# Eight of a pair's twenty probability blocks turned by VectorE and laid out by transfers, in a fused attention and mixture-of-experts block

## The chip, the cores and the metric
The kernel runs on one core of one Trainium2 chip. The metric is the time of one execution on the device in microseconds (us); lower is better. Engine names in the rows: PE is TensorE (PEld its weight loads), DVE is VectorE, ACT is ScalarE, POOL is GpSimd, SP is the engine whose queue issues the transfers (SPq).

## What is computed
Eight batch rows of 512 tokens with 128 features, all in float32. A first half is causal attention with 16 heads of 64 features, between a modulated layer norm and a gated residual; a second half applies four rounds of a mixture of four experts. Cut to what matters:

```
h = layernorm(x) * (1 + ca) + sa
q, k, v = h @ Q_w + Q_b, h @ K_w + K_b, h @ V_w + V_b       # 16 heads of 64
scores = softmax(where(causal, -1e5, q k^T / 8))            # 512 x 512 per head
x = x + ga * ((scores @ v) @ O_w + O_b)
h = layernorm(x) * (1 + cb) + sb
for r in range(4):                                          # 4 experts, the best 2 of each token
    cw = top-2 softmax of h @ Wg[r] + bg[r]
    h = h + sum_e cw[e] * (gelu(h @ W1[e] + b1[e]) @ W2[e] + b2[e])
x = x + gb * h
```

## The kernel before
**Order.** Every engine has its own instruction list, written out by hand. The attention half walks over slots: a batch row b has 8 slots s, one for each pair of heads. In slot s the same code serves several pairs: the scores of the next pair (`scored`), the transposes of pair s, the values of pair s-1 (`weighted`), the output projection of pair s-2 (`projected`), and the q, k and v of later pairs (`ITEMS`). The table `ORDER` gives for each engine the order of these parts within a slot. Semaphores are counted in absolute numbers (`after(engine, semaphore, count)`).

**A pair's path.** TensorE computes scores of four token tiles of 128 rows and up to 512 keys, for both heads (`scores`), into banks 0 to 3, 5 and 6. VectorE copies them out with the mask and takes the minimum (`minima`, line 832); ScalarE takes the exponential and its sum into `prob` (`exps`, 693); VectorE inverts the sums (`inverse`, 845), GpSimd multiplies them in (`normalise`, 1163). Because of the mask a head has ten blocks of 128x128 that aren't zero, a pair twenty. The values product needs them turned: TensorE transposes each against the identity (`turn`, 509) into banks 4, 5 and 6. A group (`CHUNKS`) is 4 or 3 blocks; per head ScalarE copies one group of four (`turned`, 704) and VectorE two of three (`turned`, 839) to `pt`. Then `values` (491) multiplies `pt` with `v_sb` in 16 matmuls into bank 4. ScalarE takes that to `att` (699), GpSimd splits it in two parts (1170, 1172), and TensorE projects it with three matmuls (419 to 421) into bank 7, added up over the row's pairs.

**What hangs on banks.** The first scores of a slot go to banks 5 and 6, so they wait until VectorE has copied the last turned groups out (`dve_pt`). The q and k products go to banks 0 and 1 behind the minima of tile 0.

**Work once a row.** In slot 2 the finished projection of the row before is turned (526) and added to x (line 875), which must be done before bank 7 takes the next row's first projection. In slot 3 VectorE takes moments of two rows (850, 855), in slot 4 it normalises two rows (863, eight instructions), in slots 4 and 5 TensorE turns the results (534).

**Transfers.** SP loads everything at the start: weights, biases, x, then the expert weights, and as the last the gate biases `bg_sb` in four transfers that copy one row of DRAM to 128 partitions. In attention SP issues nothing. In the second half it sends small expert weights through DRAM to all partitions (391 to 395) and stores finished rows (400). The second half and its end (`expert`, `shares`, `add`, `finish`, `result`) handle two rows at a time; at the very end the last expert's product, its share, GpSimd's addition to `cur`, the gate (`fin`), four transposes, the residual and the store follow each other.

Of the kernel before, what the change touches and what calls it, by code (L numbers as in the profile page):

```python
# [7 lines left out]
F32 = mybir.dt.float32  # L8
# [3 lines left out]
P = 128  # L12
# [10 lines left out]
def adaln_block(nc, ins, out):  # L23
# [65 lines left out]
    with ExitStack() as whole:  # L89
        def sb(ctx, name, shape, dt=F32):  # L90
            return ctx.enter_context(nc.sbuf_tensor(name, shape, dt))

        def sem(name):
            return whole.enter_context(nc.semaphore(name))
# [55 lines left out]
        with ExitStack() as ctx:  # L150
            for n in ("wq", "wk", "wv"):
                w_hi[n] = sb(ctx, n + "_hi", [P, H * DH], F32R)
                w_lo[n] = sb(ctx, n + "_lo", [P, H * DH], F32R)
            v_sb = [sb(ctx, f"v_sb{i}", [P, TILES, H // 2 * DH]) for i in range(2)]
            prob = sb(ctx, "prob", [P, 4, P_COLS])
            neg_s = [sb(ctx, f"neg_s{i}", [P, 2, (i + 1) * P]) for i in range(TILES)]
            pt = [sb(ctx, f"pt{i}", [P, PT_COLS]) for i in range(4)]
# [24 lines left out]
            ga_neg = cur_all[:, 1856:1856 + 2 * B]  # L182
# [11 lines left out]
        dve_wlo = sem("dve_wlo")  # L194
        pool_wlo = sem("pool_wlo")

        pe_item = {n: sem("pe_" + n) for n in ("q", "k", "v", "h", "h2")}
# [57 lines left out]
        def projected(b, s):  # L255

            return (b, s - 2) if s >= 2 else (b - 1, PAIRS + s - 2)

        def tile_count(b, pair, i, h):
# [60 lines left out]
        dve_fin = sem("dve_fin")  # L320
        dve_res = sem("dve_res")

        pool_cur = sem("pool_cur")
# [12 lines left out]

        GATE = 14
        LAST = UNITS - 1

# [17 lines left out]
        def _(sp):  # L357
# [26 lines left out]


            out_v = out.rearrange("b (t p) d -> b p t d", p=P)

# [23 lines left out]
            loops(sp, body)  # L411
            store(1, PAIRED - 1)
            sp.wait_ge(stored, 16 * B)


        @block.tensor
        def _(pe):
# [38 lines left out]
            def scores(b, s, i):  # L456
                row, pair = scored(b, s)
                if i == 1:
                    after(pe, act_item["q"], nth("q", pair, row))
                    after(pe, dve_item["k"], nth("k", pair, row))  # L460
                    if there(b):
                        after(pe, dve_pt, (b * PAIRS + s) * 4)
                if i == 3:
# [9 lines left out]
                for h in range(2):  # L473
                    half = slice(DH * h, DH * (h + 1))
                    nc.tensor.matmul(ps[bank + h][:, col:col + (i + 1) * P], q_sb[pair % 2][half, tok], k_sb[pair % 2][half, keys],  # L475
                                     start=True, stop=True).then_inc(pe_s, 1)

            def values(b, s):
                row, pair = weighted(b, s)
                if pair % (PAIRS // 2) == 0:  # L480
                    after(pe, act_item["v"], nth("v", TILES * (pair * 2 // PAIRS) + TILES - 1, row))
                if there(b):
                    after(pe, act_pt, b * H + 2 * s + 2)
                else:
                    after(pe, act_att, row * PAIRS + pair)
                after(pe, dve_pt, (row * PAIRS + pair) * 4 + 4)
                for j in range(TILES):
                    for h in range(2):
                        head = pair * 2 + h
                        v = slice(head % (H // 2) * DH, (head % (H // 2) + 1) * DH)  # L490
                        last = nc.tensor.matmul(ps[4][h * DH:(h + 1) * DH, j * P:S], v_sb[head * 2 // H][:, j, v],  # L491
                                                pt[head % 4][:, PT_OFF[j]:PT_OFF[j] + S - j * P],
                                                start=(j == 0), stop=(j == TILES - 1))
                last.then_inc(pe_pv, 1)

            def turn(b, u, c):
                if u % 2 == 0 and c == 0:
                    after(pe, pool_prob, (b * PAIRS + u // 2) * 2 + 2)
                    after(pe, act_att, b * PAIRS + u // 2 - 1)
                elif c == 0:  # L500
                    after(pe, act_pt, b * H + u)
                elif u % 2:
                    after(pe, dve_pt, (b * H + u - 1) * 2 + c)
                elif there(scored(b, u // 2)[0]):

                    after(pe, dve_min, tile_count(*scored(b, u // 2), 1, c - 1) + 1)
                for z, (i, j) in enumerate(CHUNKS[c][0]):
# [29 lines left out]
            def step(b, s):  # L537
                for part, i in ORDER["pe"]:
                    if part == "scores" and there(scored(b, s)[0]):
                        scores(b, s, i)  # L540
                    if part == "turn" and there(b):
                        turn(b, 2 * s + i // 3, i % 3)
                        if s == 2 and i == 2 and there(b - 1):
                            turn_gated(b - 1)
# [108 lines left out]
            loops(pe, body)  # L653
            expert(LAST, PAIRED * R - 1)
            finish(1, PAIRED - 1)


        @block.scalar
        def _(act):
# [41 lines left out]

            def turned(b, u):
                after(act, pe_t, (b * H + u) * 3 + 1)
                nc.scalar.copy(pt[u % 4][:, 0:S], ps[4][:, :]).then_inc(act_pt, 1)  # L704

            def step(b, s):
                for part, i in ORDER["act"]:
# [4 lines left out]
                    if part == "turn" and there(b):  # L712
                        turned(b, 2 * s + i // 3)
                    if part == "values" and there(weighted(b, s)[0]):
# [94 lines left out]
        def _(dve):  # L809
# [24 lines left out]

            def turned(b, u, c):
                after(dve, pe_t, (b * H + u) * 3 + c + 1)
                dve.sem_inc(dve_waited, 1)
                dst, width = CHUNKS[c][1], len(CHUNKS[c][0]) * P
                nc.vector.tensor_copy(pt[u % 4][:, dst:dst + width], ps[4 + c][:, 0:width]).then_inc(dve_pt, 1)  # L839

# [60 lines left out]
            def step(b, s):  # L901
                for part, i in ORDER["dve"]:
                    if part == "scores" and there(scored(b, s)[0]):
                        minima(*scored(b, s), i)
                    if part == "turn" and there(b):
                        turned(b, 2 * s + i // 3, i % 3)
                    if part == "inverse" and there(scored(b, s)[0]):
# [220 lines left out]
            shares(UNITS - 2, PAIRED * R - 1)  # L1128
            shares(UNITS - 1, PAIRED * R - 1)
            finish(1, PAIRED - 1)  # L1130
            result(1, PAIRED - 1)


        @block.gpsimd
        def _(pool):
# [144 lines left out]
            add(UNITS - 2, PAIRED * R - 1)  # L1280
            add(UNITS - 1, PAIRED * R - 1)

# [20 lines left out]
```

## Time and profile before

| | |
|---|---|
| time, median of 3 runs | 1406.48 us (1406.46 to 1406.63) |
| the profiled execution's own time | 1406.45 us |
| its span | 1404.5 us |
| attention half | about 26 to 665 us |
| TensorE busy | 1372.5 us, 98% |
| ScalarE, VectorE, GpSimd busy | 1067.7, 1025.4, 653.6 us |

The span is what the profile records between its first and last instruction; the difference to the execution's own time lies outside of it. Busy times of the engines lie beside each other. A matmul's duration overlaps with the next one's, so the distance from start to start is what a matmul costs; the chain of waits counts in such distances.

### The profile page before, as it was taken

The page shows a single profiled execution, that of the slowest core. Times are in us where ns is not written, and L with a number is a line of the kernel's source. Part 1 is how long each engine was busy: PE and PEld are TensorE (multiplying, and loading weights), DVE is VectorE, ACT ScalarE, POOL GpSimd, SP SyncE. Part 2 cuts the span into 40 slices and gives each one's busy share as a digit, 9 for nine tenths or more (in the row PEclk, how much of TensorE's full clock was granted, in tenths as well). Part 3 has the DMA queues.
Part 4 walks back from the last instruction along what each step waited for, and adds up shares of the span by engine and source line. Part 5 has one row for each costly group of instructions (what it writes and reads, how often), then busy time and mean ns, then how long its engine had stood idle before and what let it go on. Part 6 is the DMA issues. An engine that isn't in the chain of part 4 may idle for free.

```text
span 1404.5 us, 27659 instructions
## 1 busy us (share of the span) xinstructions
PE 1372.5 (98%) x7374; PEld 1032.7 (74%) x7374; DVE 1025.4 (73%) x2934; ACT 1067.7 (76%) x2438; POOL 653.6 (47%) x892
## 2 busy tenths in 40 slices
PE   6999999999999999998899999999999999999998
PEld 4666676666666666664688888788888888888886
DVE  5768778686777768674877777777777777777776
ACT  5777777767777777774777888778887887888786
POOL 4666656666666656665433333333323333333332
PEclk9999999999999999999899999999999999999999
DMA  7000000000000000000010102111111101121011
GB/s 192 3 1 2 1 1 0 1 0 1 0 0 1 0 1 0 1 1 1 31 61 31 60 32 69 39 60 53 38 68 38 60 30 60 43 63 61 30 61 46
DMA packets 37923, 43.60 MB, mean 31 GB/s; under 512 B 13717, under 2 KB 19402, under 8 KB 37834
## 3 DMA queue, kind: packets, MB, share of 16 engines
q1 hardware_dynamic: 37690, 42.29, 9.5%
q14 instruction: 66, 0.54, 0.1%
q8 instruction: 23, 0.38, 0.1%
q10 hardware_dynamic: 144, 0.39, 0.1%
HBM read 40.31 MB, written 2.36 MB: 30 GB/s over the span
## 4 chain that ended last, share of the span: by engine, by line
PE 91%; DVE 4%; ACT 2%; issue 1%; POOL 1%; SPq 1%; DMA 0%; DVEq 0%; POOLq 0%; ACTq 0%
PE bank L475 11%; PE bank L509 10%; PE bank L491 9%; PE bank L596 8%; PE bank L613 8%; PE bank L598 8%; PE bank L611 8%; PE bank L612 8%; PE bank L597 8%; PE bank L419 4%; PE bank L421 4%; PE bank L420 4%; DVE norm L863 1%; DVE hid_lo L1017 1%; ACT prob L693 1%
## 5 line engine op out<-in xcount | busy, mean ns | idle before, releaser
L1017 DVE TENSOR_TENSOR hid_lo<-bank,hid_hi 128x512 fp32r<-128x512 f32 x512 | 344.7, 689 | 161.0 <-ACT hid_hi L754 157.0
L749 ACT ACTIVATE bank<-bank,biasT 128x512 f32<-128x512 f32 x512 | 342.5, 669 | 110.1 <-PE bank L598 107.3
L1227 POOL TENSOR_TENSOR cur<-cur,share 128x512 f32<-128x512 f32 x128 | 165.4, 1292 | 487.9 <-DVE share L1025 477.4
L1163 POOL TENSOR_SCALAR prob<-prob,rinv 128x256 f32<-128x256 f32 (+3 forms) x512 | 262.2, 533 | 197.0 <-DVE rinv L845 197.0
L832 DVE CUSTOM_DVE_ANT_0 neg_s<-bank,mask 128x256 f32<-128x256 f32 (+3 forms) x512 | 224.6, 487 | 136.6 <-PE bank L475 131.4
L693 ACT ACTIVATE prob<-neg_s,negmax 128x256 f32<-128x256 f32 (+3 forms) x512 | 282.6, 555 | 38.2 <-DVE negmax L832 38.1
L754 ACT CAST hid_hi<-bank 128x512 fp32r<-128x512 f32 x512 | 295.3, 614 | 0.0
L596 PE MATMUL bank<-cur_hi,w_hi 128*128 128x512 f32 x512 | 202.8, 396 | 4.1 <-DVE hid_lo L1017 3.7
L597 PE MATMUL bank<-cur_lo,w_hi 128*128 128x512 f32 x512 | 200.7, 392 | 0.0
L598 PE MATMUL bank<-cur_hi,w_lo 128*128 128x512 f32 x512 | 200.7, 392 | 0.0
L613 PE MATMUL bank<-hid_hi,w_lo 128*128 128x512 f32 x512 | 199.4, 389 | 0.0
L611 PE MATMUL bank<-hid_hi,w_hi 128*128 128x512 f32 x512 | 199.3, 389 | 0.0
L612 PE MATMUL bank<-hid_lo,w_hi 128*128 128x512 f32 x512 | 199.2, 389 | 0.0
L509 PEld LDWEIGHTS bank<-ident,prob 128*128 128x128 f32 x1280 | 142.6, 141 | 58.7 <-issue 37.2
L509 PE MATMUL bank<-ident,prob 128*128 128x128 f32 x1280 | 164.5, 275 | 1.7 <-POOL prob L1163 1.7
L475 PE MATMUL bank<-k_sb,q_sb 64*128 64x256 f32 (+3 forms) x1024 | 155.5, 443 | 2.8 <-ACT q_sb L675 2.3
L839 DVE COPY pt<-bank 128x384 f32<-128x384 f32 x256 | 135.9, 552 | 27.5 <-PE bank L509 26.7
L491 PE MATMUL bank<-pt,v_sb 128*64 128x512 f32 (+3 forms) x1024 | 153.4, 442 | 0.3 <-ACT pt L704 0.3
L491 PEld LDWEIGHTS bank<-pt,v_sb 128*64 128x64 f32 x1024 | 68.2, 137 | 92.3 <-issue 80.1
L596 PEld LDWEIGHTS bank<-cur_hi,w_hi 128*128 128x128 f32 x512 | 96.8, 189 | 29.4 <-DVE hid_lo L1017 6.2
L699 ACT ACTIVATE att<-bank,biasT 128x512 f32<-128x512 f32 x64 | 44.0, 687 | 95.4 <-PE bank L491 95.4
L598 PEld LDWEIGHTS bank<-cur_hi,w_lo 128*128 128x128 f32 x512 | 97.0, 189 | 21.1
(137 smaller groups left out, 1950.1 us busy)
## 6 DMA issues: line engine op xcount, KB each, us to landing
cwb<-expert_weights SPq DMA_DIRECT2D x128, 256.0 KB, 3.7
expert_weights<-cwT SPq DMA_DIRECT2D x128, 2.0 KB
out_x<-x_sb SPq DMA_DIRECT2D x8, 256.0 KB, 2.3
w_raw<-in_L_ffn_W SPq DMA_DIRECT2D x1, 1024.0 KB, 12.8
prob<-in_L_attn_Q_w SPq DMA_DIRECT2D x1, 512.0 KB, 5.8
prob<-in_L_attn_K_w SPq DMA_DIRECT2D x1, 512.0 KB, 7.4
prob<-in_L_attn_V_w SPq DMA_DIRECT2D x1, 512.0 KB, 4.2
prob<-in_L_attn_O_w SPq DMA_DIRECT2D x1, 512.0 KB, 6.3
```

The costliest lines, as they stand in the source:

```text
L475: nc.tensor.matmul(ps[bank + h][:, col:col + (i + 1) * P], q_sb[pair % 2][half, tok], k_sb[pair % 2][half, keys], start=True, stop=True).t ...
L491: last = nc.tensor.matmul(ps[4][h * DH:(h + 1) * DH, j * P:S], v_sb[head * 2 // H][:, j, v], pt[head % 4][:, PT_OFF[j]:PT_OFF[j] + S - j * P],
L509: last = nc.tensor.transpose(ps[4 + c][:, z * P:(z + 1) * P], prob[:, u % 4, col:col + P], ident[:, :])
L596: nc.tensor.matmul(ps[c][:, :], w1_hi[:, e, w], cur_hi[k][:, :], start=True, stop=False)
L597: nc.tensor.matmul(ps[c][:, :], w1_hi[:, e, w], cur_lo[k][:, :], start=False, stop=False)
L598: nc.tensor.matmul(ps[c][:, :], w1_lo[:, e, w], cur_hi[k][:, :], start=False, stop=True).then_inc(pe_hid, 1)
L611: last = nc.tensor.matmul(y[:, :], w2_hi[:, e, c, :], hid_hi[n % 2][:, c, :], start=(c == 0), stop=False)
L612: last = nc.tensor.matmul(y[:, :], w2_hi[:, e, c, :], hid_lo[n % 2][:, c, :], start=False, stop=False)
L613: last = nc.tensor.matmul(y[:, :], w2_lo[:, e, c, :], hid_hi[n % 2][:, c, :], start=False, stop=(c == FC - 1))
L693: nc.scalar.activation(prob[:, head % 4, w], neg_s[i][:, h, :], ACT.Exp, scale=-1.0, bias=negmax[:, h, i:i + 1], accum_out=sums[:, head % ...
L749: nc.scalar.activation(ps[c][:, :], ps[c][:, :], ACT.Gelu_apprx_tanh, bias=biasT[:, b1:b1 + 1]).then_inc(act_hid, 1)
L1017: nc.vector.tensor_tensor(hid_lo[n % 2][:, c, :], ps[c][:, :], hid_hi[n % 2][:, c, :].bitcast(F32), ALU.subtract).then_inc(dve_lo, 1)
```

## The change
Per pair, the four blocks of column 0 of each head (keys 0 to 127), eight in all, no longer go through TensorE. VectorE turns each of their 32x32 squares with two block transposes (`turn_blocks`) and writes them to `blocks`, sorted by the partition group that a square belongs to. A transposed 128x128 block still needs its squares moved between groups of 32 partitions; for this SP stores `blocks` (512 KB) to DRAM, waits, and loads it back in four transfers (`blocks_step`), each for 32 partitions of `pt0`, in pieces of 1 KB. `blocks` is single, the DRAM tensor and `pt0` are double. The other twelve blocks go through TensorE in one run of three groups of four; ScalarE copies the first group and VectorE the other two, of 512 columns each. `values` reads column 0 from `pt0` as a four-dimensional pattern of 32 neighbouring columns, and waits for `blocks_in`. The orders within a slot change on TensorE, ScalarE and VectorE.

At the end of the kernel the last expert's product, share, gate and residual are done in two halves of 256 columns; the last addition on GpSimd is folded into VectorE's gate instruction, and the row is stored in two transfers.

```diff
-    PT_COLS = 1280
-    CHUNKS = [
-        ([(i, 0) for i in range(4)], 0),
-        ([(i, 1) for i in range(1, 4)], 512),
-        ([(2, 2), (3, 2), (3, 3)], 896),
-    ]
+    PT_COLS = 768
+    TURNED = [(h, i, j) for h in range(2) for i, j in ((1, 1), (2, 1), (3, 1), (2, 2), (3, 2), (3, 3))]
+    BLOCKS = 2 * TILES * P
...
-        "pe": [("scores", 1), ("scores", 2), ("scores", 0), ("scores", 3), ("turn", 0), ("turn", 1), ("turn", 2),
-               ("items", 0), ("turn", 3), ("turn", 4), ("turn", 5), ("rows", 1), ("project", 0), ("items", 1),
-               ("rows", 0), ("values", 0)],
-        "act": [("scores", 1), ("turn", 0), ("scores", 2), ("scores", 0), ("turn", 3), ("scores", 3), ("items", 0),
-                ("items", 1), ("rows", 0), ("values", 0)],
-        "dve": [("rows", 0), ("scores", 1), ("scores", 2), ("scores", 0), ("turn", 1), ("turn", 2), ("scores", 3),
-                ("inverse", 0), ("rows", 1), ("turn", 4), ("rows", 3), ("items", 0), ("turn", 5), ("inverse", 1),
-                ("rows", 2)],
+               ("items", 0), ("project", 0), ("rows", 1), ("items", 1), ("values", 0), ("rows", 0)],
+        "act": [("scores", 1), ("scores", 2), ("scores", 0), ("turn", 0), ("items", 0), ("scores", 3), ("items", 1),
+                ("values", 0), ("rows", 0)],
+        "dve": [("rows", 0), ("scores", 1), ("scores", 2), ("scores", 0), ("scores", 3), ("blocks", 0), ("rows", 1),
+                ("inverse", 0), ("items", 0), ("turn", 1), ("turn", 2), ("inverse", 1), ("rows", 2), ("rows", 3)],
...
+            def blocks_step(b, s):
+                sp.wait_ge(dve_blocks, b * PAIRS + s + 1)
+                sp.sem_inc(sp_waited, 1)
+                after(sp, blocks_in, (b * PAIRS + s - 1) * 64)
+                sp.dma_start(blocks_dram[s % 2], blocks[:, :]).then_inc(blocks_out, 16)
+                sp.wait_ge(blocks_out, (b * PAIRS + s) * 16 + 16)
+                sp.sem_inc(sp_waited, 1)
+                after(sp, pe_pv, b * PAIRS + s - 1)
+                for j in range(4):
+                    sp.dma_start(pt0[32 * j:32 * j + 32, s % 2, :, :],
+                                 blocks_dram[s % 2].rearrange("(i a) (j x) -> j a i x", i=4, j=4)[j]).then_inc(blocks_in, 16)
...
-                        after(pe, dve_pt, (b * PAIRS + s) * 4)
+                        after(pe, dve_pt, (b * PAIRS + s) * 2)
...
+            def weights_of(pair, h, j):
+                if j == 0:
+                    return pt0[:, pair % 2, :, :].rearrange("p i (h t x) -> p h t i x", h=2, t=TILES)[:, h, :, :, :]
+                start = (2 * pair + h) % 4 * PT_COLS + PT_OFF[j] - S
+                return pt[:, start:start + S - j * P]
...
+                after(pe, blocks_in, (row * PAIRS + pair) * 64 + 64)
...
+                for z, (h, i, j) in enumerate(TURNED[4 * g:4 * g + 4]):
                     col = P_OFF[i] + j * P
-                    last = nc.tensor.transpose(ps[4 + c][:, z * P:(z + 1) * P], prob[:, u % 4, col:col + P], ident[:, :])
+                    last = nc.tensor.transpose(ps[4 + g][:, z * P:(z + 1) * P], prob[:, (2 * s + h) % 4, col:col + P], ident[:, :])
...
+            def turn_blocks(b, s):
+                after(dve, pool_prob, (b * PAIRS + s) * 2 + 2)
+                after(dve, blocks_out, (b * PAIRS + s) * 16)
+                dve.sem_inc(dve_waited, 1)
+                pair = prob[:, 2 * s % 4:2 * s % 4 + 2, :]
+                turned_to = blocks[:, :].rearrange("p (j h t x) -> p h t j x", j=4, h=2, t=TILES)
+                nc.vector.transpose(turned_to[:, :, 0:2, :, :], pair[:, :, 0:2 * P].rearrange("p h (t j x) -> p h t j x", t=2, j=4))
+                nc.vector.transpose(turned_to[:, :, 2:4, :, :], pair[:, :, P_OFF[2]:P_OFF[2] + 6 * P]
+                                    .rearrange("p h (t j x) -> p h t j x", t=2, x=32)[:, :, :, 0:4, :]
+                                    ).then_inc(dve_blocks, 1)
...
-            expert(LAST, PAIRED * R - 1)
-            finish(1, PAIRED - 1)
+            n, e, q = LAST, LAST % E, PAIRED * R - 1
+            pe.wait_ge(dve_share, q * UNITS + n - 1)
+            pe.wait_ge(dve_lo, q * (UNITS * FC) + n * FC + FC)
+            for half in range(2):
+                y, cols = ps[5 + half][:, 0:HALF], slice(half * HALF, (half + 1) * HALF)
...
-            add(UNITS - 1, PAIRED * R - 1)
```

## Rows read from the trace of the kernel before

**Rows 1.** The page: busy us (share of the span) and instructions of each engine.
```profile
PE 1372.5 (98%) x7374; PEld 1032.7 (74%) x7374; DVE 1025.4 (73%) x2934; ACT 1067.7 (76%) x2438; POOL 653.6 (47%) x892
```
**Rows 2.** Busy us by stretch: slot 4 of a row, and eight slots' sum.
```profile
302.54:312.85 10.31, 10.23 (x69) 6.97 (x68) 9.13 (x32) 7.36 (x22) 4.27 (x7) 1.00 0.00 0
...
sum 79.87, PE 79.79 PEld 54.26 DVE 59.21 ACT 59.16 POOL 51.06; mean PE 9.97 PEld 6.78 DVE 7.40 ACT 7.39 POOL 6.38
```
**Rows 3.** Chain of waits in slot 2: start us, us, what.
```profile
282.34 2.36 PE bank L475 x16
284.70 1.24 PE bank L509 x10
285.94 0.44 PE bank L526 x4
...
287.76 1.09 PE bank L509 x10
288.85 0.43 PE bank L419
...
290.45 2.30 PE bank L491 x16
```
**Rows 4.** VectorE in order of time, slots 2 to 4: start us, us, instruction.
```profile
290.39 0.87 DVE L850 BATCH_NORM_STATS2 bn<-x_sb 128x6 f32 x4
...
293.77 0.42 DVE L832 CUSTOM_DVE_ANT_0 neg_s<-bank,mask 128x256 f32<-128x256 f32 x1
...
308.21 3.00 DVE L863 TENSOR_SCALAR norm<-x_sb,mv,rstd 128x128 f32 x8
```
**Rows 5.** VectorE's groups by form, whole span: count, busy us, mean ns.
```profile
L972 DVE STREAM_TRANSPOSE turned_logit<-bank 32x128 f32<-32x128 f32 x128 | 39.7, 310 | 1.3
L1013 DVE STREAM_TRANSPOSE cwT<-cw 128x32 f32<-128x32 f32 x32 | 6.8, 212 | 3.9
```
**Rows 6.** VectorE in order of time in slot 7, whose scores start at 332.86.
```profile
333.75 0.42 DVE L832 CUSTOM_DVE_ANT_0 neg_s<-bank,mask 128x256 f32<-128x256 f32 x1 [3.61 <-PE bank L475]
...
336.00 0.08 DVE L832 DVE_READ_ACCUMULATOR2_ANT negmax<- 128x1 f32 x1
...
337.29 0.68 DVE L832 CUSTOM_DVE_ANT_0 neg_s<-bank,mask 128x512 f32<-128x512 f32 x1
...
337.90 0.69 DVE L832 CUSTOM_DVE_ANT_0 neg_s<-bank,mask 128x512 f32<-128x512 f32 x1
...
339.31 0.74 DVE L816 TENSOR_SCALAR k_sb<-bank,biasT 128x512 f32<-128x512 f32 x1
```
**Rows 7.** Transfers, whole span: count, size of each, median us from issue to landing.
```profile
cwb<-expert_weights SPq DMA_DIRECT2D x128, 256.0 KB, 3.7
...
out_x<-x_sb SPq DMA_DIRECT2D x8, 256.0 KB, 2.3
...
prob<-in_L_attn_K_w SPq DMA_DIRECT2D x1, 512.0 KB, 7.4
```
**Rows 8.** SP's queue in order of time: start us, us of issuing.
```profile
24.48 3.39 SPq L383 DMA_DIRECT2D bg_sb<-in_L_ffn_bg  x4
...
710.31 1.75 SPq L395 DMA_DIRECT2D cwb<-expert_weights  x4
```
**Rows 9.** By stretch near the start; last columns PE clock, DMA share, GB/s.
```profile
22.00:24.00 2.00, 1.46 (x6) 1.22 (x7) 2.00 (x11) 2.00 (x9) 0.00 (x0) 1.00 1.06 369
...
44.00:46.00 2.00, 2.00 (x15) 0.99 (x12) 1.76 (x9) 1.16 (x5) 1.92 (x3) 1.00 0.07 13
46.00:48.00 2.00, 2.00 (x15) 1.78 (x14) 1.73 (x9) 1.68 (x5) 0.24 (x1) 1.00 0.00 0
```
**Rows 10.** TensorE in order of time: values of the first and last pair, last scores.
```profile
40.96 2.38 PE L491 MATMUL bank<-pt,v_sb 128*64 128x512 f32 x16
...
641.57 2.43 PE L475 MATMUL bank<-k_sb,q_sb 64*128 64x256 f32 x16
...
661.55 3.78 PE L491 MATMUL bank<-pt,v_sb 128*64 128x512 f32 x16
```

More of the change, by code:

```diff
@@ L156, in adaln_block @@
             neg_s = [sb(ctx, f"neg_s{i}", [P, 2, (i + 1) * P]) for i in range(TILES)]
-            pt = [sb(ctx, f"pt{i}", [P, PT_COLS]) for i in range(4)]
+            pt = sb(ctx, "pt", [P, 4 * PT_COLS])
+            pt0 = sb(ctx, "pt0", [P, 2, 4, BLOCKS // 4])
+            blocks = sb(ctx, "blocks", [P, BLOCKS])
             q_sb = [sb(ctx, f"q_sb{i}", [P, S]) for i in range(2)]
@@ L383, in _ @@
                 sp.dma_start(bg_sb[:, :, t, :], bg_d.partition_broadcast(P)).then_inc(ld_ffn, 16)
+            def blocks_step(b, s):
[9 more added lines that the diff above has]
+                                 blocks_dram[s % 2].rearrange("(i a) (j x) -> j a i x", i=4, j=4)[j]).then_inc(blocks_in, 16)
+            for s in range(PAIRS):
+                blocks_step(0, s)
+            with sp.Fori(1, B) as b:
+                for s in range(PAIRS):
+                    blocks_step(b, s)
             out_v = out.rearrange("b (t p) d -> b p t d", p=P)
@@ L411, in _ @@
             loops(sp, body)
-            store(1, PAIRED - 1)
-            sp.wait_ge(stored, 16 * B)
+            for half in range(2):
+                sp.wait_ge(dve_res, B + half)
+                sp.dma_start(out_v[B - 1, :, 2 * half:2 * half + 2, :],
+                             x_sb[:, (B - 1) * S + half * HALF:(B - 1) * S + (half + 1) * HALF].rearrange("p (t d) -> p t d", d=D)
+                             ).then_inc(stored, 16)
+            sp.wait_ge(stored, 16 * (B + 1))
         @block.tensor
@@ L653, in _ @@
             loops(pe, body)
-            expert(LAST, PAIRED * R - 1)
-            finish(1, PAIRED - 1)
+            n, e, q = LAST, LAST % E, PAIRED * R - 1
+            pe.wait_ge(dve_share, q * UNITS + n - 1)
+            pe.wait_ge(dve_lo, q * (UNITS * FC) + n * FC + FC)
+            for half in range(2):
+                y, cols = ps[5 + half][:, 0:HALF], slice(half * HALF, (half + 1) * HALF)
+                for c in range(FC):
+                    last = nc.tensor.matmul(y, w2_hi[:, e, c, :], hid_hi[n % 2][:, c, cols], start=(c == 0), stop=False)
+                    last = nc.tensor.matmul(y, w2_hi[:, e, c, :], hid_lo[n % 2][:, c, cols], start=False, stop=False)
+                    last = nc.tensor.matmul(y, w2_lo[:, e, c, :], hid_hi[n % 2][:, c, cols], start=False, stop=(c == FC - 1))
+                last.then_inc(pe_y, 1)
+            pe.wait_ge(dve_res, B - 1)
+            for half in range(2):
+                pe.wait_ge(dve_fin, B + half)
+                for t in range(2):
+                    tok = slice((2 * half + t) * P, (2 * half + t + 1) * P)
+                    last = nc.tensor.transpose(ps[7 if half == 0 else 4][:, t * P:(t + 1) * P], fin[1][:, tok], ident[:, :])
+                last.then_inc(pe_fin, 1)
         @block.scalar
@@ L905, in step @@
                     if part == "turn" and there(b):
-                        turned(b, 2 * s + i // 3, i % 3)
+                        turned(b, s, i)
+                    if part == "blocks" and there(b):
+                        turn_blocks(b, s)
                     if part == "inverse" and there(scored(b, s)[0]):
@@ L1128, in _ @@
             shares(UNITS - 2, PAIRED * R - 1)
-            shares(UNITS - 1, PAIRED * R - 1)
-            finish(1, PAIRED - 1)
-            result(1, PAIRED - 1)
+            added = (PAIRED * R) * UNITS - 1
+            scale = modT[:, 5, B - 1:B]
+            dve.wait_ge(pool_cur, added)
+            dve.wait_ge(cw_in[1][E - 1], PAIRED * R * 16)
+            nc.vector.tensor_scalar(fin[1][:, :], cur[1][:, :], scale, None, ALU.mult).then_inc(dve_last, 1)
+            for half in range(2):
+                cols = slice(half * HALF, (half + 1) * HALF)
+                dve.wait_ge(pe_y, added + 1 + half)
+                nc.vector.scalar_tensor_tensor(out=share[1][:, cols], in0=ps[5 + half][:, 0:HALF], scalar=biasT[:, B2 + E - 1:B2 + E],
+                                               in1=cwb[1][:, E - 1, cols], op0=ALU.add, op1=ALU.mult).then_inc(dve_share, 1)
+                dve.wait_ge(dve_last, 1)
+                dve.wait_ge(dve_share, added + 1 + half)
+                nc.vector.scalar_tensor_tensor(out=fin[1][:, cols], in0=share[1][:, cols], scalar=scale, in1=fin[1][:, cols],
+                                               op0=ALU.mult, op1=ALU.add).then_inc(dve_fin, 1)
+            for half in range(2):
+                dve.wait_ge(pe_fin, B + half)
+                xr = x_sb[:, (B - 1) * S + half * HALF:(B - 1) * S + (half + 1) * HALF]
+                nc.vector.tensor_tensor(xr, ps[7 if half == 0 else 4][:, 0:HALF], xr, ALU.add).then_inc(dve_res, 1)
         @block.gpsimd
```

58 lines of the change are left out of this document (35 added, 23 removed).

## The prediction
> **What bounds the kernel now.** First the busy table and the slices: TensorE is busy 98% of the span, in the attention half (slices 2 to 18) as in the feed-forward half [rows 1]. Then one batch row of the attention (eight slots, one head pair each) cut at the starts of the score matmuls: 79.87 us, TensorE busy 79.79; VectorE has 59.2, ScalarE 59.2, GpSimd 51.1 [rows 2]. The chain of waits in it is TensorE work almost throughout: scores 2.36 us, ten transposes 1.24, q and k (six matmuls of 0.23) 1.39, ten more transposes 1.09, project and v 1.39, values 2.30: 9.78 us [rows 2, 3]. So time taken from TensorE shows, as long as the others keep up in a shorter slot. Two slots already lean on VectorE: in slot 2 the project waits some 0.2 us for the residual add (0.43 against 0.23), and slot 4 carries eight normalising instructions of 3.00 us together [rows 3, 4].
>
> **The change part by part.** All offsets below are from S, the start of a slot's score matmuls.
>
> TensorE loses 8 of 20 transposes a slot. Ten cost 1.09 to 1.24; I take 0.109 each for those that go, 0.87 us a slot (at 0.124 it would be 1.0). A plain slot becomes 8.91. Over the row that is 6.96 us, over the 62 slots up to the last scores 54, if nothing else comes late. Work ahead of values in a slot is then 2.36 + 1.46 (12 transposes) + 1.39 + 1.39 = 6.60.
>
> The first values matmul of a head now streams 512 columns in 32-column pieces of pt0. No row has such a moving operand. Lower bound 0 (it has as many columns as before). Upper bound: these columns at half rate, 512 of 1280 columns of 2.30 us, +0.92 a slot. I take 0, nearest to the existing contiguous rows; the pieces are still runs of 32 neighbours.
>
> VectorE loses four 384-wide copies, gets two 512-wide ones (0.60 from start to start, as the 512-wide minimum), and two block transposes of 128x512. These are bounded by 0.60 each (like a copy) and by twice my value. A 32x128 transpose has 310 ns, a 128x32 one 212 [rows 5]: 98 ns for 96 columns, so 212 + 480 x 1.02 = 0.70 each, 1.42 together with a start gap. The new VectorE slot, with pitches from [rows 6]: minima start at S+0.89; tiles 1, 2 and 0 are through at +3.14; tile 3 (2 x 0.61) +4.42; blocks +5.84; reciprocal +5.96; k 0.66, +6.62; two turned copies +7.82. The next scores wait for both copies, thus 7.86 against TensorE's 8.91: covered by 1.05 us in a plain slot.
>
> Slot 2: the residual add (512 wide, 0.66 like k) is now behind the blocks and ends at +6.51. The project needs it; TensorE is there at 2.36+1.46+0.44+1.39 = 5.65. The wait is 0.9 instead of 0.2: -0.7. Slot 3: both moment groups (3.4 us from 290.39 to the next minima) [rows 4] shift the minima by 0.8, within the cover. Slot 4: the 3.00 us of normalising stand between blocks and k, so VectorE ends at 7.86+2.99 = 10.85, against TensorE's 10.31-0.87-0.08 = 9.36: -1.5, partly paid for by the 0.08 stall that goes. So the full row is 79.87-6.96+0.7+1.41 = 75.0 us, a gain of 4.85. Rows 1 to 6: 29.1. Row 0 from slot 2 on: 5.2, less 0.4 in slot 4. Row 7 up to slot 6: 5.2-0.7 = 4.5. Sum 38.4.
>
> ScalarE loses one copy (0.58) of 7.3 us, and q goes ahead of the 512-wide exponentials: hidden in 8.9. GpSimd gets the first reciprocal at +5.96 and the second at about +8.0; its two groups of about 2.05 end at +10.2, 1.3 us after the next S. The transposes want them at +2.36 and the block transposes at +4.4: covered. If that cover went, each us would show on TensorE.
>
> The transfers: 0.5 MB out, wait, four reads of 128 KB in, all from SP's queue, which otherwise has no work in attention. Out: 256 KB stored took 2.3 us; the engines moved 369 GB/s when full, so 256 KB more is 0.7: 3.0 [rows 7, 9]. In: four issues take 1.75 [rows 8], the last starts at 1.32; a landing of 3.0, between 2.3 and the 3.7 of four 256 KB ones. Round trip L = 0.1+3.0+0.1+1.32+3.0 = 7.5; with some margin for the receipt 7.9. Bounds 2.3+0.2+1.32+2.3 = 6.1 and 7.4 (a 512 KB load) +0.2+1.32+4.4 = 13.3. There is time from blocks (+5.84) to values in the next slot, 8.91-5.84+6.60 = 9.7 us (9.1 behind slot 3). Covered by about 1.5 us. In the loop over two slots, blocks to values to next scores to blocks, two slots cost L+8.1 once L is over this.
> The Trainium skill, "DMA: Bandwidth & Descriptors", section "Anatomy of one DMA", gives 2.0 us and bytes at 436 GB/s for a DMA on its GpSimd path, and warns that a receipt from HBM can be surprisingly slow; by it, as an estimate, out is 3.2 us and L 7.1. The 2.3 us of the 256 KB store lies near that formula's 2.6; the warning would be the round-trip rival below. No number here rests on it.
>
> Start: the small bias loads. SP issues four bg_sb loads until 27.9 [rows 8]. Long behind that the DMA share is still 0.07 in 44 to 46 us, about one engine of sixteen, and only then 0.00 [rows 9]. I assume that the first block store (VectorE done about 31.6) is spread over all engines of the same queue, and that its piece on that engine stands behind these loads. So it ends near 46.5, the reads at 51.0, and the first values start there instead of at 40.96 [rows 10]. TensorE will have stood still for 11 us; behind such an idle time, at the end of the attention, values took 3.78 us against 2.30 [rows 3, 10], and the scores behind lose another 1. So slot 2 begins 10.0+1.5+1.0 = 12.5 us later than before. This is paid once. If the store isn't held, that start is 0.7 earlier than before.
>
> Drain: the last pair's blocks end at S+10.07+1.42 = 11.5, with L 19.4; before, its values began at 661.55-641.57 = 20.0 [rows 10]. The pair before it: blocks 5.84+7.9 = 13.74, where TensorE came to its values at about 13.55. Loss 0.2.
>
> End: the last expert by halves drops GpSimd's last add and halves share, fin, result and store; but the second multiply now waits for all four hid_lo where before it began with the first. Between 0 and 2 us gained: I take 1.3. The feed-forward half else is untouched.
>
> Sum: 38.4-12.5-0.2+1.3 = 27.0. The span 1404.5 becomes 1377.5. The profiled execution took 1406.45, 1.95 beyond its span, and is 0.03 under the median: 1379.5 us.
>
> **The rivals.**
> A, the store isn't held at the start (its packets pass, or the busy engine isn't among its engines). For: only 1 engine of 16 is busy. Against: same queue. 38.4+0.7-0.2+1.3 = 40.2: 1366.3.
> B, slower than before: the round trip sets the slot. For: no transfer of 512 KB beside reads of 1 KB pieces is in the trace, loads of that size took up to 7.4. Against: 369 GB/s were moved. It begins to count above L = 9.1 to 9.7; a row is then 4 x (8.1+L). It eats the whole gain at 75.0+27/7.75 = 78.5, L = 11.5; at the bound 13.3 a row is 85.6, giving 1462. At 10.5 it is 74.4, hardly more than forecast; at 11, 76.4: 1390.
> C, VectorE becomes the bound, block transposes at twice the price (their output is scattered in 32-column squares). The slot is then 9.28: +0.4 in plain slots, +1.4 in slots 2 and 4, 5.6 a row, 43 in all: 1422. At one and a half times only slots 2 to 4 notice, 1.6 a row: 1392. Against: the output of a transpose is written at the same rate in both rows.
> D, the piecewise operand runs at half rate: 0.92 in seven slots (slot 4 hides it), 6.4 a row, 50: 1429.
> E, the change saves all 0.87 and VectorE's late slots cost nothing (GpSimd, ScalarE and VectorE overlap better than my offsets): 13.8 back in all (6 x 2.1, 0.4, 0.7 and a little), with the held start 1366.
>
> **How the numbers follow.** Forecast 0.44 (its own range 1370 to 1390, from 0.109 against 0.124 per transpose, 0 to 2 at the end, 1.2 against 1.42 for the blocks). A 0.17. E 0.07. B 0.11, half of it slower than before. C 0.15, a third slower. D 0.06, slower. Measurement can tell 0.2%, 2.8 us, from no change. Slower 0.055+0.05+0.06 = 0.165; same 0.025 (B and C pass through there); faster 0.81. The range, leaving out the far ends of B, C, D and of A with E together: 1360 to 1406.
>
> **What would show it.** TensorE slots of 8.9 us, 10.2 in slot 2 and 10.8 in slot 4; block transposes near 0.70 us; issue of the store to the last landing near 7.8; TensorE idle some 11 us before the first values near 51 us, then slower matmuls; 12 transposes in about 1.4 us. It would be wrong if values wait for the reads in each slot, if the first of the values matmuls is far over 0.62 us, or if the opening wait is missing.

## The result, and the profile after

The changed kernel takes 1370.82 us (median of 4 runs, 1370.27 to 1371.8) against 1406.47 (4 runs beside it): ratio 0.9748, 95% interval 0.9731 to 0.9765. The forecast was 1379.5. The span is 1369.8 us where it was 1404.5.

First the page: busy times, the two new kinds of transfer (count, KB of each, us from issue to landing), and the traffic.
```profile
PE 1319.5 (96%) x6874; PEld 981.6 (72%) x6874; DVE 1039.8 (76%) x2938; ACT 1029.9 (75%) x2374; POOL 652.6 (48%) x891
...
prob_blocks<-blocks SPq DMA_DIRECT2D x64, 512.0 KB, 2.6
pt<-prob_blocks SPq DMA_DIRECT2D x256, 128.0 KB, 3.0
```
TensorE lost 53 us of busy time [rows 1] and 500 instructions; the span lost 35. Of the 18 us between them some 12 are a wait of TensorE near the start, shown below. Some 5 stand in the rows, where TensorE now idles 0.8 us each (73.82 - 73.02) and idled 0.1 before.

One row of the attention by slots (us of the slot; busy us of PE, PEld, DVE, ACT, POOL; clock, DMA share, GB/s), slots 0, 2, 3 and 4 of eight:
```profile
257.30:266.19 8.89, 8.89 (x58) 5.80 (x58) 6.57 (x23) 6.69 (x20) 5.58 (x11) 1.00 0.38 119
...
275.08:285.33 10.25, 9.59 (x63) 6.16 (x62) 9.09 (x36) 6.92 (x20) 6.72 (x13) 1.00 0.36 119
285.33:294.23 8.90, 8.90 (x59) 5.80 (x58) 7.46 (x30) 6.68 (x20) 7.04 (x11) 1.00 0.29 99
294.23:303.81 9.58, 9.48 (x60) 6.15 (x61) 8.68 (x31) 7.34 (x21) 4.77 (x9) 1.00 0.33 110
...
sum 73.82, PE 73.02 PEld 47.67 DVE 60.63 ACT 54.39 POOL 51.06; mean PE 9.13 PEld 5.96 DVE 7.58 ACT 6.80 POOL 6.38
```
The row went from 79.87 [rows 2] to 73.82 us. The plain slots (0, 1, 3 and 7) are 8.89 to 8.91 and slot 2 is 10.25, as forecast; slot 4 is 9.58, not 10.85. (Slot 4 begins here at 294.23, where the matmul before its scores ends. From start to start of the scores, 294.16 to 303.81, it is 9.65; the kernels below are compared with that.) The engines sit in the chain of waits as before [rows 3], with the transposes as one piece:
```profile
287.69 1.46 PE bank L554 x12
```
The first matmul of a head, whose operand now comes in pieces of 32 columns, has a mean of 631 ns over the whole span against 625 before. It is 620 in the first kernel below, which has no wait at the start. So the pieces have no price.

SP's queue near the start (start us, us of issuing), then TensorE at the first values, with the idle time before them in brackets:
```profile
24.13 3.29 SPq L397 DMA_DIRECT2D bg_sb<-in_L_ffn_bg  x4
30.34 0.35 SPq L405 DMA_DIRECT2D prob_blocks<-blocks  x1
46.58 1.76 SPq L410 DMA_DIRECT2D pt<-prob_blocks  x4
```
```profile
51.14 4.37 PE L538 MATMUL bank<-pt,v_sb 128*64 128x512 f32 x16 [12.48 <-DMA pt<-prob_blocks]
55.43 2.43 PE L513 MATMUL bank<-k_sb,q_sb 64*128 64x256 f32 x16
```
From the first store's issue to the reads, which wait for its landing, are 16.2 us; the usual store lands in 2.6. By stretch (first number after the stretch: us; last three: clock, DMA share, GB/s):
```profile
31.00:42.00 11.00, 6.21 (x39) 4.31 (x37) 5.09 (x20) 7.48 (x24) 3.64 (x7) 0.98 0.05 2
...
44.00:46.00 2.00, 0.00 (x0) 0.00 (x0) 0.00 (x0) 0.00 (x0) 0.00 (x0) 0.50 0.61 234
```
The store is not being moved slowly, it has not begun: until 42 us only 2 GB/s go. In the trace's packets none of its 128 pieces of 4 KB starts before 42.9 us, when 207 of the bias loads' 2048 pieces of 16 B are left, and the last ends at 46.2. The values begin at 51.14 (forecast: 51.0). TensorE has stood still since 38.7 us, its granted clock is 0.50 (the level of 1.2 GHz) from 42 us on, and the values last 4.37 us instead of 2.38.

### The profile page after: what moved, and what is told of

It reads as the page before. It is cut to its first block, busy times and chain, and to the rows that moved or that the text cites. A ratio compares the mean times of both kernels' runs of the same rounds, so it can differ in the third digit from the quotient of the medians.

```text
span 1369.8 us, 26980 instructions
## 1 busy us (share of the span) xinstructions
PE 1319.5 (96%) x6874; PEld 981.6 (72%) x6874; DVE 1039.8 (76%) x2938; ACT 1029.9 (75%) x2374; POOL 652.6 (48%) x891
## 4 chain that ended last, share of the span: by engine, by line
PE 84%; DVE 7%; issue 4%; DMA 2%; POOL 1%; ACT 1%; SPq 1%; DVEq 0%; POOLq 0%; ACTq 0%
PE bank L538 10%; PE bank L513 9%; PE bank L641 8%; PE bank L643 8%; PE bank L658 8%; PE bank L642 8%; PE bank L657 8%; PE bank L656 8%; PE bank L554 5%; PE bank L457 4%; PE bank L459 4%; PE bank L458 4%; DMA prob_blocks<-blocks 1%; DVE neg_s L894 1%; DVE norm L937 1%
## 5 line engine op out<-in xcount | busy, mean ns | idle before, releaser
L894 DVE CUSTOM_DVE_ANT_0 neg_s<-bank,mask 128x256 f32<-128x256 f32 (+3 forms) x512 | 220.1, 487 | 102.7 <-PE bank L513 97.7
L554 PEld LDWEIGHTS bank<-ident,prob 128*128 128x128 f32 x768 | 82.8, 141 | 51.5 <-issue 38.7
L642 PEld LDWEIGHTS bank<-cur_lo,w_hi 128*128 128x128 f32 x512 | 97.0, 189 | 20.0
L656 PEld LDWEIGHTS bank<-hid_hi,w_hi 128*128 128x128 f32 x508 | 95.3, 188 | 19.8
```

Source lines behind the costliest of these rows:

```text
L642: nc.tensor.matmul(ps[c][:, :], w1_hi[:, e, w], cur_lo[k][:, :], start=False, stop=False)
L656: last = nc.tensor.matmul(y[:, :], w2_hi[:, e, c, :], hid_hi[n % 2][:, c, :], start=(c == 0), stop=False)
```

## The experiments

**The small bias loads at the start.** The gate biases come in once instead of four times, and VectorE reads them with a stride of zero:
```diff
-            for t in range(TILES):
-                sp.dma_start(bg_sb[:, :, t, :], bg_d.partition_broadcast(P)).then_inc(ld_ffn, 16)
+            sp.dma_start(bg_sb[:, :, :], bg_d.partition_broadcast(P)).then_inc(ld_ffn, 16)
```


> The changed kernel with the gate biases loaded once (one transfer, 64 B to each partition, 128 pieces) instead of four times in pieces of 16 B; VectorE reads the row broadcast over the four token tiles. Theory (the first block store stands in its queue behind the small loads on the one busy engine): it lands in about 3 us instead of 16.2, the first values start near 39 instead of 51.1, without slow matmuls behind, slot 2 at about 41.2 instead of 55.4: 14 us less, 1357. Rival (the first store is slow by itself, as the first write to that DRAM tensor, or the idle time has another cause): no change, 1371.

Measured: 1357.51 us (1356.83 to 1358.22), ratio 0.9649 (0.9633 to 0.9665), 13.3 us under the change. SP's queue, then TensorE:
```profile
24.53 0.83 SPq L396 DMA_DIRECT2D bg_sb<-in_L_ffn_bg  x1
31.02 0.35 SPq L404 DMA_DIRECT2D prob_blocks<-blocks  x1
33.73 2.85 SPq L409 DMA_DIRECT2D pt<-prob_blocks  x4
```
```profile
39.23 2.38 PE L537 MATMUL bank<-pt,v_sb 128*64 128x512 f32 x16
41.53 2.43 PE L512 MATMUL bank<-k_sb,q_sb 64*128 64x256 f32 x16
```
From issue of the store to the reads are 2.7 us instead of 16.2, nothing waits at the first values, and they run at their usual 2.38. Slot 2 begins 13.9 us earlier, which is the whole difference. So the small loads held the store. Whether their number counts or their pieces isn't separated: the one load has 128 pieces of 64 B, the four had 2048 of 16 B.

Is it the shared queue? The same four loads, sent from GpSimd's queue instead, before SP has issued its last weights:
```diff
-                sp.dma_start(bg_sb[:, :, t, :], bg_d.partition_broadcast(P)).then_inc(ld_ffn, 16)
+                pool.dma_start(bg_sb[:, :, t, :], bg_d.partition_broadcast(P)).then_inc(ld_bg, 16)
```


> The changed kernel with the same four small-piece loads, but issued from GpSimd's queue just before its first slot; SP's queue holds nothing in front of the first store. Theory (order within SP's queue holds the store): first values near 39, about 1357 to 1359. Rival (what counts is that one of the sixteen engines is busy, whichever queue its work came from): the store lands only with the loads, first values at 48 us or later, 1368 or more.

Measured: 1370.05 us, ratio 0.9738 (0.9722 to 0.9754), as the change. The queues of SP and GpSimd in order of time, then TensorE:
```profile
18.85 3.22 POOL L1297 DMA_DIRECT2D bg_sb<-in_L_ffn_bg  x4
31.14 3.26 SPq L404 DMA_DIRECT2D prob_blocks<-blocks  x1
45.18 1.76 SPq L409 DMA_DIRECT2D pt<-prob_blocks  x4
```
```profile
49.73 4.24 PE L537 MATMUL bank<-pt,v_sb 128*64 128x512 f32 x16 [10.32 <-DMA pt<-prob_blocks]
```
From the store's issue to the reads are still 14.0 us, as the rival in the expectation said. But this run doesn't leave SP's queue empty in front of the store. The gate weights `wg_sb`, which SP sent before it, with the us from issue to landing, in the change and in this kernel; then GpSimd's queue (packets, MB, share of 16 engines):
```profile
wg_sb<-in_L_ffn_Wg SPq DMA_DIRECT2D x1, 8.0 KB, 9.1
```
```profile
wg_sb<-in_L_ffn_Wg SPq DMA_DIRECT2D x1, 8.0 KB, 24.2
```
```profile
q0 software_dynamic: 128, 0.03, 1.1%
```
Sent by GpSimd, the loads are other pieces: 64 of 512 B, of 3.9 us each in the median, in place of 2048 of 16 B. They slow SP's own weight loads, which in the change have landed by 28 us. Here 253 pieces of 2 KB and all 512 pieces of `wg_sb` are moved behind the store's issue, the last at 42.7 us, and the store's pieces run between 38.5 and 44.6. So the run doesn't tell the two causes apart: the order within SP's queue, with its own weights now in front, and something that the queues share. The Trainium skill, "DMA: Bandwidth & Descriptors", section "Queues, rings and completion order", says that an engine takes turns between its queues, packet by packet. No run here shows whether a store passes small pieces of another queue.

**Do the transfers cost anything in the steady slots?** The store and the reads are left out, with the waits for them; `pt0` stays zero, so the first 128 keys don't enter the attention's output.
```diff
-                after(pe, blocks_in, (row * PAIRS + pair) * 64 + 64)
+                after(pe, pool_zero, 1)
```


> The changed kernel without the stores and reads of the blocks and without their waits; pt0 is set to zero once and values multiplies with it, so the first key tile is left out of the attention. VectorE still turns the blocks. Theory (in the steady slots the transfers cost nothing): it saves the start wait with the slow matmuls (14 us) and about 1.5 us in the drain, 1355, and the slots stay 8.90, 10.25 and 9.58. Rival (110 GB/s beside the engines slow them, or the operand of 32-column pieces is read slower behind a fresh write): slots below 8.8, 1345 or less.

Measured: 1359.44 us (1356.04 to 1360.65), ratio 0.9653 (0.9637 to 0.9669): not to be told from one bias load. (Its four bias loads hold no store, since there is none.) Slots 2 to 5 are 10.26, 8.89, 9.79 and 8.73, where the change's are 10.25, 8.90, 9.65 and 8.75. So half a megabyte out and in per slot is hidden wholly. Why slot 4 is even longer without it stays open.

**How much cover is left.** The store is made twice, then three times, each behind the landing of the one before:
```diff
-                sp.dma_start(blocks_dram[s % 2], blocks[:, :]).then_inc(blocks_out, 16)
-                sp.wait_ge(blocks_out, (b * PAIRS + s) * 16 + 16)
+                for again in range(2):                                    # 3 in the second kernel
+                    sp.dma_start(blocks_dram[s % 2], blocks[:, :]).then_inc(blocks_out, 16)
+                    sp.wait_ge(blocks_out, (b * PAIRS + s) * 32 + 16 * again + 16)
```


> The changed kernel, each block store issued twice, one after the other with a wait, before the reads. The round trip grows by 2.7 us, from 7.1 to 9.8. Theory (slots are covered until the time from blocks at S+5.3 to values in the next slot, 8.9-5.3+6.6 = 10.2 us, is used up; 9.5 behind slot 3): slots stay at 8.9, only behind slot 3 up to 0.3, and start and drain pay 2.7 each: 1376 to 1379. Rival (the transfers already set the slot, or take time from the engines): half of 2.7 us in each of 62 slots, 1454, or a few tenths in each, 1390.

> The store of the blocks is made three times, each behind the landing of the one before, so that the round trip grows to about 7.1 + 2 x 3.8 = 14.7 us (the second store added 3.8 in e6_store_twice). Theory (rival B's loop: two slots cost L + 8.1 once the round trip sets them; with two stores that gave 4 x 19.0 = 76.0 a row, and 76.1 was measured): a row is 4 x 22.8 = 91.2 us, 15.1 over that of two stores, 7.75 rows, so 1393.3 + 117 + 3.8 at the start = 1514 us, ratio 1.077. Rival (every slot waits its whole lack of 14.7 - 9.7 = 5.0 us): a row of 73.8 + 40 = 113.8 us, 1690 us, ratio 1.20. Rival (only the slot behind slot 3 and the like wait, as a share of the transfers overlaps): below 1450 us.

Measured: 1393.31 us, ratio 0.9902 (0.9885 to 0.9918), with two stores; 1517.3 us, ratio 1.079 (1.0763 to 1.0816), with three. Two stores: SP's queue, and what TensorE waited for between 60 and 600 us (total, times, longest), with one such wait:
```profile
296.49 1.75 SPq L411 DMA_DIRECT2D pt<-prob_blocks  x4
301.57 4.10 SPq L406 DMA_DIRECT2D prob_blocks<-blocks  x2
308.03 1.74 SPq L411 DMA_DIRECT2D pt<-prob_blocks  x4
```
```profile
PE bank L539 <- DMA pt<-prob_blocks: 12.9, 14, 1.5
```
```profile
312.66 2.37 PE L539 MATMUL bank<-pt,v_sb 128*64 128x512 f32 x16 [1.53 <-DMA pt<-prob_blocks]
```
From the first store to the reads are 5.3 us in most slots and 6.5 in this one. With 0.2 before and 4.3 behind (three issues and a landing) the round trip L is 9.8 in most and 11.0 here. TensorE's long waits follow the longer ones; the two that follow a trip of 5.3 are of 0.2 us. In this slot the blocks were done 0.17 us before the store, at 301.40, and TensorE stood ready for the values at 312.66 - 1.53 = 311.13: a cover of 9.7 behind slot 3, where the prediction had worked out 9.1. A row is 75.2 to 76.1, 1.3 to 2.3 us over the change's, where I had expected hardly anything: the mean L was right, its spread wasn't looked at. The few late round trips of a row cost 15 of the 22 us; 3 more fall on the start and 4 behind the last scores.

Three stores: SP's queue, and TensorE's waits between 60 and 620 us:
```profile
284.48 5.90 SPq L406 DMA_DIRECT2D prob_blocks<-blocks  x3
292.75 1.74 SPq L411 DMA_DIRECT2D pt<-prob_blocks  x4
294.76 6.50 SPq L406 DMA_DIRECT2D prob_blocks<-blocks  x3
```
```profile
PE bank L539 <- DMA pt<-prob_blocks: 76.1, 40, 4.4
```
The time hits the expected 1514, but not for the reason given. Over the rows a pair holds the queue for 7.9 to 10.5 us of stores, 8.8 in the mean, so L is 0.1 + 8.8 + 4.4 = 13.3, not 14.7. The loop would give 4 x 21.4 = 86 a row; measured are 86 to 93, 90 in the mean. A part of the gap is SP's queue itself. A pair holds it for its stores and for 2.0 us of reads, and in 22 of 48 pairs the next store starts right behind the reads (292.75 + 2.01 = 294.76) although its blocks have been ready for over 0.3 us (here since 294.40): it waited for the queue. The queue alone, 8 x 10.8 = 86 a row, doesn't give 90 either, and how the two limits add up is not shown. What is shown is that the other side of the round trip lies at +8% and is steep.

**Slot 4.** VectorE of the changed kernel there, and beside it GpSimd:
```profile
298.52 0.71 DVE L910 STREAM_TRANSPOSE blocks<-prob 128x512 f32<-128x512 f32 x1
299.15 0.67 DVE L911 STREAM_TRANSPOSE blocks<-prob 128x512 f32<-128x512 f32 x1
299.74 2.10 DVE L937 TENSOR_SCALAR norm<-x_sb,mv,rstd 128x128 f32 x8
301.75 0.17 DVE L919 RECIPROCAL rinv<-sums 128x4 f32<-128x4 f32 x1
301.84 0.72 DVE L878 TENSOR_SCALAR k_sb<-bank,biasT 128x512 f32<-128x512 f32 x1
302.48 1.28 DVE L901 COPY pt<-bank 128x512 f32<-128x512 f32 x2
```
```profile
302.13 4.10 POOL L1255 TENSOR_SCALAR prob<-prob,rinv 128x256 f32<-128x256 f32 x8 [4.73 <-DVE rinv L919]
```
The eight normalising instructions take 2.10 us where they took 3.00 [rows 4]. In the kernel before, they began 0.1 us behind the start of the reciprocal, and GpSimd's multiplications, which start with that reciprocal, ran beside them. Now the reciprocal stands behind them and GpSimd is idle meanwhile. Theory: GpSimd beside them costs the 0.9 us. To test it the reciprocal goes ahead again, nothing else:
```diff
-        ("blocks", 0), ("rows", 1), ("inverse", 0),
+        ("blocks", 0), ("inverse", 0), ("rows", 1),
```


> The changed kernel with the first reciprocal of a slot in front of the row work instead of behind it on VectorE, so GpSimd multiplies probabilities while VectorE normalises. Theory (normalising took 3.00 us before and 2.10 after because GpSimd's multiplications ran beside it before and don't after): the eight instructions take 3.0 again, slot 4 goes from 9.65 to about 10.5, six rows: 5 us more, 1376. Rival (their speed has another cause, such as where x and norm lie): 2.1 as now, slot 4 not longer, 1371 or less, since GpSimd starts earlier.

Measured: 1377.01 us, ratio 0.9785 (0.9765 to 0.9805), 6.2 us over the change, with slot 4 at 10.54 instead of 9.65. VectorE and GpSimd:
```profile
302.35 3.00 DVE L937 TENSOR_SCALAR norm<-x_sb,mv,rstd 128x128 f32 x8
```
```profile
302.63 2.13 POOL L1255 TENSOR_SCALAR prob<-prob,rinv 128x256 f32<-128x256 f32 x4 [2.73 <-DVE rinv L919]
```
The 3.00 are back. GpSimd's four take 2.13, as beside the normalising in the kernel before (2.12), and 2.06 without it in the change. The instruction's group by form (count, busy us, mean ns), in the kernel before, the changed one and this one:
```profile
L863 DVE TENSOR_SCALAR norm<-x_sb,mv,rstd 128x128 f32 x48 | 18.0, 448 | 0.0
```
```profile
L937 DVE TENSOR_SCALAR norm<-x_sb,mv,rstd 128x128 f32 x48 | 12.6, 340 | 0.0
```
```profile
L937 DVE TENSOR_SCALAR norm<-x_sb,mv,rstd 128x128 f32 x48 | 18.0, 449 | 0.0
```
The same instruction on the same data, 340 ns alone and 449 beside GpSimd. The theory holds. Slot 4 is 0.89 us longer, which over six rows is 5.3 of the 6.2 us.

**Slot 2.** The residual add goes ahead of the block transposes, so that the project doesn't wait for it:
```diff
-        ("scores", 3), ("blocks", 0), ("rows", 1), ("inverse", 0),
+        ("scores", 3), ("rows", 1), ("blocks", 0), ("inverse", 0),
```


> The changed kernel with the row work in front of the block transposes on VectorE. Theory (slot 2's 10.25 us come from the projection's wait for the residual add behind the blocks): the wait of 0.7 goes, slot 2 is 9.6, 7 x 0.65 = 4.5 less, 1366; slot 4 stays, as VectorE's sum is the same, and its blocks leave 2.1 later, at about 7.4, which leaves 8.8 us for a round trip of 7.1. Rival (slot 2 is held by something else, or the later blocks of slot 4 make values wait): no gain, or slot 5 longer.

Measured: 1369.94 us, ratio 0.9741 (0.9722 to 0.9761), not to be told from the change. TensorE's waits between 60 and 600 us, in the change and in this kernel:
```profile
PE bank L457 <- DVE x_sb L949: 4.6, 7, 0.7
```
```profile
PE bank L457 <- DVE negmax L894: 2.4, 6, 0.4
```
Slot 2 falls from 10.25 to 9.34, more than the expected 9.6; the whole doesn't get the expected 4.5 us. Slot 3 rises from 8.90 to 9.57: its minima stand behind the moments, which start no earlier, and TensorE, now early, meets them. Three quarters come back as the next wait, and a row is 0.2 shorter (73.60 for 73.82).

Then all together: the bias once, this order, and four of slot 4's normalising instructions moved to the start of slot 5:
```diff
-                if (s, i) == (4, 1) and there(b + 1):
+                if (s, i) == (5, 0) and there(b + 1):
```


> The changed kernel with the gate biases loaded once, the row work in front of the blocks, and the second row's normalising moved from slot 4 to the start of slot 5 on VectorE. Expected from the parts: 14 less at the start, 4.5 in slot 2, and slot 4 down from 9.65 to TensorE's own 9.35, 6 x 0.3: 1370.8 - 14 - 4.5 - 1.8 = 1350.5. Rival (GpSimd's multiplications of the slot before run beside the moved normalising at the start of slot 5 and make it slow, so that the minima start late): slot 5 grows by what slot 4 gains, 1352.5.

Measured: 1364.98 us (1362.84 to 1370.37), ratio 0.9705 (0.9683 to 0.9728), slower than with the bias alone and far from the expected 1350.5 and its rival's 1352.5. The moved four (min, median and max ns of one), and GpSimd beside them:
```profile
L936 DVE TENSOR_SCALAR norm<-x_sb,mv,rstd x4: 333/594/1282, 295.3 to 296.6; 128x128 f32 x4
```
```profile
295.69 0.62 POOL L1261 TENSOR_SCALAR att_hi<-att 128x512 fp32r<-128x512 f32 x1
296.39 1.37 POOL L1263 TENSOR_TENSOR att_lo<-att,att_hi 128x512 fp32r<-128x512 f32 x1
```
They meet GpSimd's splitting of `att` and take 2.56 us together, where four alone take 1.1. The last of them starts at 296.6, within GpSimd's subtraction, and takes 1.28: it ends at 297.85, and the subtraction at 297.76. The minima of slot 5 begin late and slot 5 grows from 8.74 to 10.58.

Without that move, the other two edits alone:

> The gate biases loaded once, and in slot 2 the residual add ahead of the block transposes; the normalising of slot 4 stays where the change has it. This tells which of the edits of e9_all_three made that kernel slower than e1_bias_once. Theory (moving the normalising instructions into slot 5, beside GpSimd's multiplications, did it): the order of slot 2 brings what it brought in e8_rows_before_blocks, 0.24 us a row net, 7 rows, 1.7 us: 1357.5 - 1.7 = 1355.8 us, ratio 0.9637. Slot 2 at 9.34, slot 3 at 9.57, slots 4 and 6 as in e1. Rival (the order of slot 2 does it together with the earlier start): about 1365 us, ratio 0.970.

Measured: 1355.14 us (1353.62 to 1357.88, 5 runs), ratio 0.9634 (0.962 to 0.9648), slots 9.35, 9.63, 9.66, 8.74 from slot 2 on. So moving the normalising cost 9.8 us. This is the fastest median of all, though its interval overlaps that of the bias alone (0.9633 to 0.9665): what the order of slot 2 adds, some 2 us, isn't separated from nothing.

**The end by itself.** The kernel before with only the end of the change (product, share, gate and residual by halves):

> The kernel before with the end of the change alone: last expert, share, gate, residual and store in halves, no last addition on GpSimd. Theory (this part is worth what the two traces show between the same instruction and the end, 1.24 us): 1405.2, ratio 0.9991. Rival (nothing is left of it, or waiting for all four hid_lo costs more): 1406.5 or above.

Measured: 1404.9 us (1402.14 to 1406.11, 12 runs) against 1406.98 (17 runs), ratio 0.9983 (0.9972 to 0.9994). That is a gain of 0.8 to 3.9 us, in which the forecast's 1.3 and the 1.24 between the two traces both lie.

## Why the prediction was right, step by step

The predicted gain was 27.0 us, the measured one 34.7 in span. Both traces at the same places:

| term | forecast | measured | how measured |
|---|---|---|---|
| attention rows | +38.4 | +46.6 | last scores 641.57 [rows 10] to 607.11, and the start added back |
| start | -12.5 | -12.2 | slot 2 of row 0 at 55.43, was 43.26 |
| drain, and opening of the second half | -0.2 | -1.0 | last full pass of the hidden layer at 1356.71, was 1390.17 (33.46) |
| end | +1.3 | +1.2 | from there to the last instruction 13.09, was 14.33 |

These places of the changed kernel, TensorE's and then ScalarE's:
```profile
607.11 1.35 PE L513 MATMUL bank<-k_sb,q_sb 64*128 64x256 f32 x8
...
633.93 0.48 PE L627 MATMUL bank<-cur_hi,wg_now 128*128 128x512 f32 x1 [3.75 <-POOL wg_now L1359]
```
```profile
1356.71 1.36 ACT L811 ACTIVATE bank<-bank,biasT 128x512 f32<-128x512 f32 x2 [1.40 <-PE bank L643]
```

- **Transposes, 0.87 a slot:** right, 8.89 to 8.91 for 8.91; twelve cost 1.46.
- **Block transposes:** right, 706 and 670 ns for a forecast of 0.70 each. Rival C is out. The minima and blocks follow each other without gaps, though, so the blocks end at S+5.5 (299.74 - 294.23) and not at +5.84.
- **Slot 2, -0.7:** right, 10.25 of 10.3; the wait is 0.7 at its longest.
- **Slot 4, mis-sized:** this is the one term that is far off. The sum added 1.41 us a row for VectorE (10.85 against TensorE's 9.36, less 0.08). Measured are 9.58, so 0.14 would have been right; TensorE idles 0.1 there. The step took over 3.00 us for the normalising as if it belonged to the instruction. It belonged to its neighbour, and the change moved that. Of the 1.27 us between 10.85 and 9.58, 0.89 is this (10.54 against 9.65), and the blocks that end 0.34 earlier fit the rest. Six rows at 1.2 are 7.2 of the 8.2 us by which the attention's rows did better than forecast. Rival E named the size (slots 2 and 4 cost nothing) but not this way: slot 2 costs its 0.7.
- **Round trip, 7.9 of 9.7:** right, with 0.8 us to spare. Store 2.6, reads 3.0, four issues 1.73, so L = 7.1; no wait for it in a steady slot. By the formula of the Trainium skill, "DMA: Bandwidth & Descriptors", section "Anatomy of one DMA", the store was estimated at 3.2; it took 2.6. That formula's L of 7.1 is met by luck: the reads took 3.0, against 2.3 by it. Rival B was a matter of some 2.6 us of cover: one more store costs 22 us, two more 146.
- **Piecewise operand:** right at nothing. Rival D is out.
- **Start, -12.5:** right in size, and that the small loads are the cause is shown. Its terms are off and cancel in part: 10.2 for the later start (10.0 forecast), 2.0 for slow values (1.5), and nothing for slow scores (1.0), which take their usual 2.43 at 55.43. The size came from the time at which the transfers fell silent [rows 9] and so didn't need the right mechanism. The one given was wrong in a part: not only the piece on the one busy engine waited, the whole store did, and none of it moved before 42.9 us. That the order in SP's queue does it is neither shown nor refuted. Rival A is what remains when the loads are few: then slot 2 starts 1.7 us earlier than before, not 0.7.
- **Drain, -0.2:** from the last scores to the gate's first matmul are 26.82 us (633.93 - 607.11), and were 27.52: a gain of 0.7.
- **Second half, 0 forecast:** its opening lost 1.7 us: 35.16 us ahead at the gate's first matmul (669.09 to 633.93), 33.46 later. Eleven us behind the gate TensorE is busy throughout, at a granted clock of 0.92 before (first row: us, busy us, clock, DMA share, GB/s) and 0.79 after (second). The time at the level of 1.2 GHz (matmuls 0.43 us apart instead of 0.23) falls on other work now: from the gate's first matmul the clock is low at -1.2 to 5.6 and 9.0 to 12.4 us before, and at 1.5 to 4.9 and 8.4 to 15.2 after. Between the kernels measured here the time from the gate to the end varies by 2.4 us (734.1 to 736.5). No run tested what sets it.
```profile
680.00:690.00 10.00, 10.00 (x43) 7.79 (x43) 6.20 (x14) 7.40 (x15) 0.17 (x1) 0.92 0.24 81
```
```profile
645.00:655.00 10.00, 10.00 (x37) 7.82 (x36) 5.42 (x14) 6.41 (x13) 0.04 (x1) 0.79 0.28 86
```

## What to carry to other kernels

A duration in a trace belongs to an instruction together with what ran beside it; before a reordered list is priced, look what its neighbours on the other engines will be, and price it by a row with that neighbour. A large transfer can stand still behind thousands of small pieces that are under way, so look how many pieces the loads before it have, and give a broadcast few and long ones. A cover must hold for the late round trips too, not only for the mean one. And where an edit takes a wait away, the next one is found in the same list: the residual add gave 0.9 us in slot 2 and 0.7 of it came back in slot 3.

## What the runs showed of the hardware

- VectorE's `tensor_scalar` from SBUF to SBUF (128x128, float32) takes 340 ns alone, 449 on average beside GpSimd's multiplications, and up to 1282 beside GpSimd's subtraction of two SBUF tiles, which itself lasts 1.37 instead of 1.28. Four multiplications take 2.12 or 2.13 us beside it and 2.06 without it. The Trainium skill, "SBUF — State Buffer", section "Who interferes with whom", says that `tensor_scalar` can run in a mode that needs the port pair shared with GpSimd, and that the one who comes second is blocked for the whole instruction. The 1282 ns agree with a block until the subtraction ends: the instruction starts within it and ends 0.1 us behind it. With a mean of 449 beside multiplications of 530 an instruction loses far less than a whole one.
- Four loads of 8 KB that copy one row to 128 partitions in 2048 pieces of 16 B keep a store of 512 KB, issued 6 us behind the first of them, from starting until 42.9 us and from landing until 46.6; one load of 8 KB in 128 pieces of 64 B doesn't. Sent from GpSimd's queue the four loads are 64 pieces of 512 B, of 3.9 us each, and SP's loads of weights land up to 15 us later.
- Transfers of 110 GB/s through a whole attention half cost the four compute engines nothing that these runs can measure.
